# High and low value parts as one matmul of 129 columns, for three of four query tiles

### What does this kernel compute?

```python
att = jnp.einsum('bqhd,bkhd->bhqk', q, k) * scale
att = jnp.where(causal, att, -jnp.inf)
att = jax.nn.softmax(att, axis=-1)
y = jnp.einsum('bhqk,bkhd->bqhd', att, v)
```

### What does the change do?

For the first three query tiles of a chunk the high part of the probabilities is multiplied with all 129 columns of `v_ext` in one matmul, into 129 columns of the accumulator; the fourth tile keeps its two matmuls of 65 and 64 columns into the same 65 columns, as a bank has no room for four times 129. The low part of the probabilities goes on into the first 65 columns. When a chunk closes, VectorE scales the first 64 columns of the three tiles, then the fourth tile, and then adds the scaled low columns of the three tiles with one instruction each.

```diff
+JOINED = TPC - 1
...
-        def acc_of(n_chunk):
...
-            return acc_bank[n_chunk % 2][:, 0:TPC * VW].rearrange("p (t w) -> p t w", w=VW)
+        def acc_of(n_chunk, j, first=0, width=VX):
+
+            return acc_bank[n_chunk % 2][:, j * VX + first:j * VX + first + width]
+
+        def joined_of(n_chunk):
+
+            return acc_bank[n_chunk % 2][:, 0:JOINED * VX].rearrange("p (t w) -> p t w", w=VX)
+
+        def sums_of(n_chunk):
+
+            return acc_bank[n_chunk % 2][:, HD:(TPC - 1) * VX + VW:VX]
...
-                        acc = acc_of(c)[:, j, :]
-                        nc.tensor.matmul(acc, lhs, v_ext[h][:, kb, 0:VW], start=fresh, stop=False, skip_group_check=True)
-                        nc.tensor.matmul(acc[:, 0:HD], lhs, v_ext[h][:, kb, VW:VX], start=False, stop=False, skip_group_check=True)
+                        if j < JOINED:
+                            nc.tensor.matmul(acc_of(c, j), lhs, v_ext[h][:, kb, :], start=fresh, stop=False, skip_group_check=True)
+                        else:
+                            nc.tensor.matmul(acc_of(c, j, 0, VW), lhs, v_ext[h][:, kb, 0:VW], start=fresh, stop=False, skip_group_check=True)
+                            nc.tensor.matmul(acc_of(c, j, 0, HD), lhs, v_ext[h][:, kb, VW:VX], start=False, stop=False, skip_group_check=True)
...
-                nc.vector.reciprocal(recip[:, q % 2, :], acc_of(c)[:, :, HD]).then_inc(sums_ready, 1)
+                nc.vector.reciprocal(recip[:, q % 2, :], sums_of(c)).then_inc(sums_ready, 1)
...
-                dst = heads_out[:, c * TPC:(c + 1) * TPC, h * HD:(h + 1) * HD]
-                r = recip[:, q % 2, :].rearrange("p (t o) -> p t o", o=1).broadcast_to([P, TPC, HD])
-                nc.vector.tensor_tensor(dst, acc_of(c)[:, :, 0:HD], r, ALU.mult).then_inc(normed, 1)
+                three, fourth = [heads_out[:, c * TPC + first:c * TPC + end, h * HD:(h + 1) * HD] for first, end in ((0, JOINED), (JOINED, TPC))]
+                both = joined_of(c)
+                r = recip[:, q % 2, 0:JOINED].rearrange("p (t o) -> p t o", o=1).broadcast_to([P, JOINED, HD])
+                nc.vector.tensor_tensor(three, both[:, :, 0:HD], r, ALU.mult).then_inc(joined, 1)
+                nc.vector.tensor_scalar(fourth[:, 0, :], acc_of(c, JOINED, 0, HD), recip[:, q % 2, JOINED:TPC], None, ALU.mult)
+                dve.wait_ge(joined, a + (q + 1))
+                for j in range(JOINED):
+                    ins = nc.vector.scalar_tensor_tensor(out=three[:, j, :], in0=both[:, j, VW:VX], scalar=recip[:, q % 2, j:j + 1],
+                                                         in1=three[:, j, :], op0=ALU.mult, op1=ALU.add)
+                ins.then_inc(normed, 1)
```

More of the change, by code:

```diff
@@ L362, in block_kernel @@
         sums_ready = sem("sums_ready")
+        joined = sem("joined")
         normed = sem("normed")
@@ L615, in pv_lo @@
                     for j in range(j0, TPC):
-                        last = nc.tensor.matmul(acc_of(c)[:, j, :], prob_lo[:, n % RING, at + (j - j0) * P:at + (j - j0 + 1) * P],
+                        last = nc.tensor.matmul(acc_of(c, j, 0, VW), prob_lo[:, n % RING, at + (j - j0) * P:at + (j - j0 + 1) * P],
                                                 v_ext[h][:, kb, 0:VW], start=False, stop=opens(n + 1), skip_group_check=True)
```

### What did one profiled run look like?

How to read it: one execution, slowest core, us unless ns; L and a number is a source line. 1 busy time by engine, 2 the same in 40 slices (tenths; PEclk the granted TensorE clock), 3 DMA queues, 4 the chain that set the end, 5 groups by cost and what they waited for, 6 DMA issues and landing times.

```text
span 820.2 us, 28172 instructions
## 1 busy us (share of the span) xinstructions
PE 785.3 (96%) x11373; PEld 511.5 (62%) x11373; DVE 615.9 (75%) x1588; ACT 468.2 (57%) x809; POOL 618.2 (75%) x632
## 2 busy tenths in 40 slices
PE   6799999999999999999999999999999999799994
PEld 2255666566656665666666656656665679667773
DVE  3978787878787878787877787787878624766678
ACT  4346666665666566666666666666665671324452
POOL 6678898889888987998899888988889990114431
PEclk9789999999999999999999999999999999969998
DMA  4520404040404030412032212312144000000001
GB/s 142 126 66 2 92 2 102 2 92 2 102 2 92 18 86 2 92 40 64 14 79 54 50 34 59 64 40 54 40 86 124 15 2 2 2 1 1 0 1 52
DMA packets 18777, 38.95 MB, mean 47 GB/s; under 512 B 2704, under 2 KB 10288, under 8 KB 18544
## 3 DMA queue, kind: packets, MB, share of 16 engines
q1 hardware_dynamic: 16608, 35.68, 19.6%
q10 hardware_dynamic: 2064, 1.70, 0.6%
HBM read 5.53 MB, written 1.05 MB: 8 GB/s over the span
## 4 chain that ended last, share of the span: by engine, by line
PE 86%; DVE 5%; POOL 4%; issue 1%; ACT 0%; DVEq 0%; POOLq 0%; ACTq 0%
PE bank L589 14%; PE bank L586 14%; PE bank L605 10%; PE bank L539 10%; PE bank L606 8%; PE bank L616 8%; PE bank L487 6%; PE bank L488 6%; PE bank L489 6%; POOL prob_lo L1287 4%; PE bank L588 2%; PE bank L551 2%; DVE part_max L1008 1%; DVE ops L1201 1%; DVE ops L1098 1%
## 5 line engine op out<-in xcount | busy, mean ns | idle before, releaser
L1287 POOL TENSOR_TENSOR prob_lo<-prob 128x512 f16<-128x512 f32 (+1 forms) x576 | 556.8, 994 | 79.1 <-ACT prob L840 76.6
L840 ACT ACTIVATE prob<-bank 128x512 f32<-128x512 f32 (+1 forms) x576 | 329.2, 574 | 234.8 <-PE bank L589 223.1
L1008 DVE TENSOR_REDUCE part_max<-bank 128x1 f32<-128x512 f32 x384 | 238.3, 683 | 44.0 <-PE bank L539 42.3
L586 PE MATMUL bank<-ops 128*128 128x512 f16 (+3 forms) x640 | 222.6, 348 | 0.0
L589 PE MATMUL bank<-ops 96*128 96x512 f16 (+3 forms) x640 | 221.2, 350 | 0.0
L605 PEld LDWEIGHTS bank<-v_ext,prob 128*128 128x128 bf16 x2176 | 166.4, 99 | 80.9 <-issue 37.1
L605 PE MATMUL bank<-v_ext,prob 128*128 128x65 f16 x2176 | 213.1, 193 | 1.9 <-ACT prob L840 0.7
L606 PE MATMUL bank<-v_ext,prob 128*128 128x64 f16 x2176 | 211.8, 195 | 0.0
L606 PEld LDWEIGHTS bank<-v_ext,prob 128*128 128x128 bf16 x2176 | 156.7, 97 | 34.1
L616 PE MATMUL bank<-v_ext,prob_lo 128*128 128x65 f16 x2176 | 159.6, 193 | 0.9 <-POOL prob_lo L1287 0.8
L1005 DVE CUSTOM_DVE_ANT_0 bank<-bank,mask_qk 128x128 f32<-128x128 f32 (+3 forms) x256 | 117.9, 522 | 13.8 <-PE bank L539 12.9
(11 more groups left out here) (161 smaller groups left out, 1212.6 us busy)
## 6 DMA issues: line engine op xcount, KB each, us to landing
ops<-pair_qk SPq DMA_DIRECT2D x62, 256.0 KB, 4.5
ops<-pair_qk SPq DMA_DIRECT2D x15, 512.0 KB, 4.7
w2T<-pair_qk SPq DMA_DIRECT2D x8, 256.0 KB, 5.6
w1T<-pair_qk SPq DMA_DIRECT2D x7, 256.0 KB, 6.0
w_cur<-w_all ACTq DMA_DIRECT2D x7, 192.0 KB, 4.3
x_sb<-in_L_attn_x_dram SPq DMA_DIRECT2D x4, 256.0 KB, 4.5
oT<-in_L_attn_w_kv_up_dram SPq DMA_DIRECT2D x1, 1024.0 KB, 8.4
ops<-pair_qk SPq DMA_DIRECT2D x8, 128.0 KB, 2.9
```

Source lines behind the costliest of these rows:

```text
L586: nc.tensor.matmul(part, ops[h][:, KA, keys], ops[h][:, QA, qs], start=True, stop=False)
L840: nc.scalar.activation(prob[:, n % RING, 0:width], score_bank[n % 2][:, 0:width], ACT.Exp).then_inc(exps, 1)
L1008: ins = nc.vector.tensor_reduce(part_max[:, t, g:g + 1], src[:, 0:n], AX.X, ALU.max)
L1287: nc.gpsimd.tensor_tensor(prob_lo[:, n % RING, 0:width], src, hi_of(src), ALU.subtract).then_inc(lo_pool, 1)
```

### How fast was the old version?

| | |
|---|---|
| Time, median of 3 runs | 822.04 us (821.11 to 822.69) |
| Profiled execution | 822.08 us, span 820.2 us |
| PE busy, 100 to 600 us | 99.8% |
| VectorE busy, 100 to 600 us | 77 to 81% |
| GpSimd busy, 100 to 600 us | 86 to 88% |
| L605 and L606, high matmuls | 2176 each |
| L616, low matmuls | 2176 |
| L1048, scaling of a closed chunk | 64, mean 419 ns |

### What was expected?

The prediction took TensorE to bound the loop over head pairs. Its sum was 822.0 - 7.5 (joined matmuls) + 9 (waits for VectorE) = 823.5, and a little for closer places: 824 us, range 817 to 829.

### Did it help?

The kernel now needs 2.0% more time.

The changed kernel takes 837.93 us (837.22 to 838.37) where the kernel before takes 821.58 us (820.28 to 822.69): a ratio of 1.0200, interval 1.0184 to 1.0217. That is 16.35 us slower, outside the predicted range.

What follows compares the result with a forecast made beforehand.

Steps and rivals of the forecast that it cites:

- TensorE's gain: Loop over head pairs: 1536 of 2176 pairs of matmuls are joined, about 5 ns each, 7.5 us off TensorE, all on the path.
- VectorE's cost of a closing: At each of 64 chunk closings: five instructions take about 1.07 us, 0.7 us more than one product, 45 us in all.
- The row maxima behind the closing of a second chunk: Fourth maximum of the next batch waits for its work bank behind VectorE: some 15 places, 0.6 us each, 9 us.
- Most of it hides, but not where a chunk closes between a batch of maxima and a projection or turn: VectorE's 45 us mostly hides in its idle fifth of the loop; only each head's second chunk closes so, 9 us.
- a little for closer places elsewhere: Other places in the loop where VectorE's longer closing might delay TensorE: a little on top of 823.5 us, giving 824 us.
- The closings of the first and third chunks, which were to hide: VectorE's 0.7 us more at these closings falls under most of it hides; only second-chunk closings were given a cost.

### Why was the prediction wrong?

The change was forecast at 824 us, between 817 and 829; it took 837.93 us, 16.35 us slower than before. The main cause is VectorE's longer closing of a chunk (five instructions for one), 1.03 us instead of 0.33 us, at the two kinds of place where TensorE waits for it; the forecast counted one of them. With all joined matmuls kept and one product per closing, as before (which leaves the low columns of the three tiles out of the result), the kernel took 813.86 us beside 820.64 us; with the longer closings alone, and no joined matmul, 844.10 us beside 822.33 us.

- **TensorE's gain, forecast at 7.5 us: right.** Three joined matmuls start over 0.17 us, 57 ns each, where a pair of 65 and 64 columns took 62.5 ns; times 1536 that is 8.4 us, and the run with the short closings gained 6.8 us. The Trainium skill ("VectorE: DVE Perf Modes", section "The TRN2 errata — SBUF-src ops pay a fixed extra latency per instruction") gives a matmul 6 cycles plus one per column, at least 60, at 2.4 GHz; an estimate by it is 59 ns for the pair and 56 ns for the joined one. The trace agrees on the joined one and shows more for the pair, so the gain is larger than that estimate would make it.
- **VectorE's cost of a closing, forecast at 0.7 us more: right.** It is 1.03 us against 0.33 us. The 64-wide operations follow each other at 0.19 to 0.2 us (one starts at 295.29, the next at 295.48). The same section of the Trainium skill gives an operation that reads PSUM 120 cycles plus one per column at 0.96 GHz, by estimate 192 ns for 64 columns, and the trace agrees; for the 192-wide product it would be 325 ns, and the trace shows 0.26 to 0.28 us to the next start, which decides.
- **The row maxima behind the closing of a second chunk, forecast at 15 places of 0.6 us, 9 us: near enough.** The fourth maximum of a batch needs the work bank that VectorE reads just after the closing. With the short closing back at the second chunks alone the kernel took 1.0096 of the kernel before instead of 1.0200, 8.5 us of 821.6. The trace of the change has 14 such waits, not 15, and at one of them TensorE takes 1.72 us from the last score to the next high matmul instead of 0.97, 0.75 us more.
- **"Most of it hides, but not where a chunk closes between a batch of maxima and a projection or turn", with half a microsecond as "a little for closer places elsewhere": this step failed.** It took one kind of waiting place for all of them. A second kind was missed: when a head begins its second chunk, its first matmul needs the accumulator bank of the last chunk of the head before, and only the first chunk, three units, lies between the two. That bank is free when VectorE has closed the chunk. In the kernel before TensorE came there just as VectorE was done: the product ended at 331.44 and the matmul began at 331.59. With the change the last add ends at 296.14 and the matmul begins at 296.29; TensorE takes 1.35 us instead of 0.61 us from the last score to that matmul. Times 15 heads that is 11 us. With the short closing back at the fourth chunks alone the kernel took 1.0067 instead of 1.0200, 10.9 us less, and the distance was back at 0.64 us.
- **The closings of the first and third chunks, which were to hide: mostly right.** With the short closing back at these, half of all closings, the kernel was 1.9 us faster, with intervals that overlap (1.0149 to 1.0206 against 1.0184 to 1.0217).

Put together by the runs: 10.9 us for the accumulator, 8.5 us for the fourth maximum, 1.9 us for the rest, less 6.8 us of gain, is 14.5 us; the change measured 16.35 us, and each of these terms is uncertain by 2 to 3 us. The traces of the kernel before and of the change, one execution of each, set side by side matmul by matmul, say the same: from the first high matmul to the last TensorE loses 11.0 us at the first matmul of 15 second chunks (0.73 us each), 10.1 us at 14 fourth maxima, and 1.1 us at 7 places behind the closing of a third chunk (0.15 us each), and gains 7.2 us elsewhere, 15.0 us in all. The waiting place that was left out accounts for most of the distance between the forecast and the result.

The Trainium skill ("Perfetto Trace Analysis", section "Matmuls") advises letting independent groups of matmuls rotate through PSUM banks, so that the evacuation of one overlaps the next group's matmuls. Here the accumulators rotate over two banks, and the trace shows the limit: what the evacuation may take is the length of the group between, and behind the last chunk of a head that is three units.

### What carries over to other kernels?

Work that moves from the bounding engine to one with a fifth of its time idle was paid for here at the places where the bounding engine waits for the other's answer: 29 places of some 0.7 us, not 64 closings, and not nothing. So list every such wait (work banks, accumulators, results that are read back), and for each compare when the answer is ready with when it is needed. A place that the list of waits does not show may be at its edge: here the matmuls that started 0.05 to 0.15 us behind the end of the VectorE instruction that frees their bank had no slack, and 0.7 us more on VectorE became 0.74 and 0.75 us more on TensorE. With buffers in rotation look for the shortest group between two uses of a buffer, not the mean one: at the accumulators the same closing hid behind the longer groups and cost 0.74 us behind the group of three units.

### What was not expected of the hardware?

A matmul that waits for VectorE began 0.15 us behind the end that the trace gives for VectorE's last instruction where the accumulator was waited for (331.44 to 331.59, and 296.14 to 296.29), but 0.05 to 0.06 us behind it at the work bank (343.70 to 343.75, and 352.13 to 352.19). The distance is the same with and without the change, so it does not enter the difference; why the two differ was not tried.
